# Attention with a gated FFN on eight cores: output products ahead of the sums with v, and the first batch's spread over two steps of three

## Chip, cores and metric

The kernel runs on the 8 cores of one Trainium2 chip. Each core works on 2 of the 16 sequences and the cores exchange nothing. The metric is the device time in microseconds (us) of the slowest core, as the median of several executions. The profile is of one execution, on its slowest core (core 7 here).

## The reference, cut to what matters

```python
xn = layernorm(x)                               # x: 16 x 1024 x 256
query = heads(ct_q @ Wu_q) + heads(rope(ct_q @ Wq_r))      # 16 heads of 16
key   = heads(ct_kv @ Wu_k) + heads(rope(xn @ Wk_r))
value = heads(ct_kv @ Wu_v)
attn = softmax(einsum('bhqd,bhkd->bhqk', query, key) / scale)
out  = einsum('bhqk,bhkd->bhqd', attn, value)   # 16 x 16 x 1024 x 1024 weights
s = out @ Wo + Wo_b
g = silu(ffn(xn))                               # two layers with ternary weights
return x + s * g
```

## The kernel before

A first part (up to some 138 us) makes queries, keys, values and nearly all of the gate g. The attention stage follows. Its instructions are written out in one order for each engine and synchronised by semaphores; every engine takes its own in order.

The stage has 8 groups G of four heads, 4 for each of a core's 2 batches b, and a group has 16 steps s: 2 halves of the queries (512 each) by 8 key blocks (128 each). A step of the whole stage has the number n = 16 G + s, 0 to 127. In step n

- TensorE makes the score products of the step (line 1758, tile `scores`, four matmuls on 49 of each 64 rows; a ring of three pairs of banks);
- ScalarE takes two exps of 1024 columns (line 1898, tile `probs`, two buffers);
- TensorE makes `pv(n - 1)` (line 1738, tile `sums`, eight records that run four at a time): the exps of the step before, times v and a column of ones. It waits for these exps. Eight steps add up in one bank, `sums`, which VectorE then copies out (line 1921, `evacuate`, in the steps with s = 8 and s = 0), and the next `pv` waits for that copy.

The copied sums go through DMAs (from SyncE's queue) into `o` (unnormalised heads) and `den_s` (the sums of the exps). Two groups, 8 heads, fill one half k of `o`. VectorE normalises this half in four chunks of 256 queries (`normalise`, lines 1939, 1943, 1946; it signals `o_ready`).

Then come the output products, `out @ Wo`: for each batch b and half k there are 8 tiles t of 128 queries, and each tile is made in two halves of 128 columns by `piece(b, k, t, half)` (line 1775, tile `shared`, two TensorE records each). There is one bank for them. So the first half of a tile waits until VectorE has read the tile before (`y_free`) and for its chunk (`o_ready`). When the second half is done, VectorE multiplies the tile with the gate (line 1993, `gated`, signals `y_free`) and adds it to the residual (line 1995). The first result of a batch waits also for GpSimd's bias adds (line 2097).

The table `FIRST_PIECE` gives for each (b, k) the step of the first half and a pace: half number i of that projection comes in step first + i * pace // 2. Pace 2 puts one into every step, pace 3 one into two of three steps. For the last (b, k) only four tiles, on 64 rows, are made this way; the others come in `finish`. In the function `group` VectorE's order within one step is: `evacuate`, then `add_part` of a tile that ends in this step, then `normalise`.

Of the kernel before, what the change touches and what calls it, by code (L numbers as in the profile page):

```python
# [40 lines left out]
NG = H // GH  # L41
# [9 lines left out]
STEPS = GH * QT // HEAD_TILES  # L51
# [153 lines left out]
def build_program(nc, x, pack0, pack1, pack2, buv, wo, bo, wup, wdn, cos, sin, eye16, out):  # L205
# [5 lines left out]
    with ExitStack() as ctx:  # L211
# [71 lines left out]
        with ExitStack() as part2:  # L283
            attend(nc, sem, part2, block, scores16, repeat, finished, B, x, wo, bo, pack0, v_ones, gate, half_scale,
                   qk_max, shared, scores, sums, out, rest=rest)
# [3 lines left out]
        with ExitStack() as part3:  # L289
            def sem3(name):  # L290
                return part3.enter_context(nc.semaphore(name + "_exact"))

            def sb3(name, shape, dt=F32):
                return part3.enter_context(nc.sbuf_tensor(name + "_exact", shape, dt))

            attend(nc, sem, part3, block, Scores(nc, sem3, sb3, True, thirds_d, B), repeat, finished, B, x, wo, bo,
                   pack0, v_ones, gate, half_scale, qk_max, shared, scores, sums, out, thirds)
# [1185 lines left out]
def attend(nc, semaphore, ctx, block, sc, repeat, finished, B, x, wo, bo, eye, v_ones, gate, half_scale, qk_max, shared,  # L1483
# [80 lines left out]
    def ahead(G, s):  # L1564

        u = G * STEPS + s + LEAD
        return u // STEPS, u % STEPS
# [5 lines left out]
    def part_number(b, k, t):  # L1573

        if b == B - 1 and k == KD - 1:
            return TILES * (KD * b + k) + (t - LATE if t >= LATE else t + LATE)
        return TILES * (KD * b + k) + t


    FIRST_PIECE = {(b, 0): ((b * NG + 3) * STEPS + 8, 2) for b in range(B - 1)}  # L1580
    FIRST_PIECE |= {(b, 1): ((b + 1) * NG * STEPS + 14, 3) for b in range(B - 1)}
    FIRST_PIECE |= {(B - 1, 0): ((G_ALL - 2) * STEPS + 7, 2), (B - 1, 1): ((G_ALL - 1) * STEPS + 7, 2)}
    FIRST_CHUNKS = (5, 8, 10, 12)
    pieces = {}
    for (b, k), (first, pace) in FIRST_PIECE.items():
        tiles = range(LATE, TILES) if (b, k) == (B - 1, KD - 1) else range(TILES)
# [4 lines left out]
    def parts_before(n):  # L1591

        return sum(half for m, all_of in pieces.items() if m < n for b, k, t, half in all_of)
# [16 lines left out]
    def chunk_count(b, k, t):  # L1610

        ends = b == B - 1 and k == KD - 1
        if not ends:
            return NCH * (KD * b + k) + t * P // CHUNK + 1
        return NCH * (KD * b + k) + (t * P // CHUNK + HALF_CHUNKS) % NCH + 1
# [95 lines left out]
    def _(pe):  # L1711
        def wait_for_stack(G, u):
            if u == 0:
                pe.wait_ge(sc.stack_loaded[G % NG], 16 * sc.STACK_DMAS * (G // NG + 1))

        def maxima_products(G, u, t):

            g, j, qt = G % NG, u * HEAD_TILES // QT, u * HEAD_TILES % QT + t
            rows, col = sc.rows(j, False), j // sc.pack
            queries = sc.stack["q"][rows, g, col, qt * P:(qt + 1) * P]  # L1720
            for c in range(sc.sampled):
                index = (G * STEPS + u) * UNIT + sc.sampled * t + c
                if index:

                    pe.wait_ge(max_free, index)
                nc.tensor.matmul(for_max[:, 0:P], queries, sc.stack["k"][rows, g, col, c * P:(c + 1) * P],
                                 start=True, stop=True).then_inc(max_full, 1)

        def pv(n):

            G, s = n // STEPS, n % STEPS
            b, g = G // NG, G % NG
            pe.wait_ge(exp_done, 2 * n + 2)
            if s % KT == 0 and n:

                pe.wait_ge(evacuated, n // KT)
            for j in range(GH):
                last = nc.tensor.matmul(sums[32 * j:32 * j + 32], v_ones[:, b, s % KT, g * GH + j], probs[:, s % 2, j],  # L1738
                                        start=(s % KT == 0), stop=(s % KT == KT - 1))
            last.then_inc(pv_done, 1)  # L1740

        def score_products(n, i):

            G, s = n // STEPS, n % STEPS
            g = G % NG
            if 2 * n + i >= RING:

                pe.wait_ge(exp_done, 2 * n + i + 1 - RING)
            elif not exact and 2 * n + i < 2:

                rest["pair_banks_read"](pe)
            elif not exact:
                rest["hidden_banks_read"](pe)
            queries = slice(s // KT * BT, (s // KT + 1) * BT)
            for r in range(2):

                rows, col = sc.rows(2 * i + r), (2 * i + r) // sc.pack
                mm = nc.tensor.matmul(scores[:, slot(G, s, i), r],  # L1758
                                      sc.stack["k"][rows, g, col, s % KT * P:(s % KT + 1) * P],
                                      sc.stack["q"][rows, g, col, queries], start=True, stop=True)  # L1760
            mm.then_inc(st_full, 1)

        def piece(b, k, t, half):
            number = part_number(b, k, t)
            rows = PLACED_ROWS if (b, k) == (B - 1, KD - 1) else slice(0, P)
            if number == 0 and half == 0:
                pe.wait_ge(weights_loaded, 32)
                if not exact:
                    rest["last_down_read"](pe)
            if number and half == 0:  # L1770

                pe.wait_ge(y_free, number)
            pe.wait_ge(o_ready, chunk_count(b, k, t))
            columns = slice(half * P, (half + 1) * P)
            mm = nc.tensor.matmul(projected[:, columns], o[rows, k, t * P:(t + 1) * P], wo_s[rows, k, columns],  # L1775
                                  start=True, stop=True)
            if half:
                mm.then_inc(y_full, 1)

        def group(G):  # L1780
            b, g = G // NG, G % NG
            if exact:
                pe.wait_ge(sc.shift_loaded, 16 * sc.SHIFT_DMAS * (G + 1))
            else:
                pe.wait_ge(sc.stack_loaded[g], 16 * sc.STACK_DMAS * (b + 1))
                pe.wait_ge(sc.group_shift_loaded[g], 16 * sc.SHIFT_DMAS * (b + 1))
            for s in range(STEPS):
                n = G * STEPS + s
                ahead_G, u = ahead(G, s)
                more = exact and ahead_G < G_ALL  # L1790
                if more:
                    wait_for_stack(ahead_G, u)
                if n or exact:
                    for i in range(2):
                        if exact or (n, i) != (1, 0):
                            score_products(n, i)
                if more:
                    if parts_before(n) and n - 1 in pieces:

                        pe.wait_ge(y_free, parts_before(n))  # L1800
                    for t in range(HEAD_TILES):
                        maxima_products(ahead_G, u, t)
                if not exact and n == 0:
                    score_products(1, 0)
                    continue
                if not exact and G == 0 and s % 2:
                    if n == 1:
                        rest["shared_read"](pe)
                    sc.sampled_products(nc, pe, shared[:], 1, s // 2)
                if not exact and SUM_STEP <= n < SUM_STEP + NT:  # L1810
                    rest["last_sum"](n - SUM_STEP)
                for pair, first in enumerate(DOWN_STEPS):
                    if not exact and (n - first) % 2 == 0 and first <= n < first + 2 * KF:
                        rest["last_down"](pair, (n - first) // 2)
                if not exact and n == 1:
                    rest["sums_and_values_ready"](pe)
                if n:
                    pv(n - 1)
                if more and n in pieces:

                    pe.wait_ge(max_free, (ahead_G * STEPS + u + 1) * UNIT)
                for what in pieces.get(n, ()):
                    piece(*what)

        def first_half(t):

            pe.wait_ge(o_ready, chunk_count(B - 1, KD - 1, t))
            nc.tensor.matmul(last_tile(t), o[:, KD - 1, t * P:(t + 1) * P], wo_s[:, KD - 1], start=True, stop=True
                             ).then_inc(y_full, 1)
# [345 lines left out]
```

## Time and profile before

| | |
|---|---|
| median of 3 runs | 403.6 us (403.28 to 404.07) |
| the profiled execution | 403.63 us, its span 401.7 us |
| spans of the eight cores | 399.6 to 401.7 us |
| mean granted clock of TensorE | 0.986 |
| TensorE, ScalarE busy | 374.6 us, 339.6 us |
| exps of the attention stage | 256, from 138.4 us on |
| output products, TensorE records | 112, mean 326 ns |

The span runs from the first to the last instruction of the core; the execution's own time lies 1.9 us above it. "Busy" is the time in which an engine had an instruction running. A row of the timeline merges instructions of a kind that follow each other; what stands in brackets at its end is the idle time ahead of it and what ended it.

### The profile page before, as it was taken

Reading aid. Unit: us, or ns where it says so; the run is one execution under the profiler, and the core shown is the slowest. Engines: PE = TensorE matmul, PEld = TensorE weight load, DVE = VectorE, ACT = ScalarE, POOL = GpSimd, SP = SyncE. Lnnn points to the kernel's source line nnn. Section 1 sums busy time; section 2 is a strip of 40 time slices with the busy share of each in tenths; the row PEclk is TensorE's granted clock in tenths of the full one; section 3 lists DMA queues with packets and bytes.
Section 4 is the critical chain, followed back from the end, with each engine's and each line's share of the span. In section 5 each row is a group of like instructions: output and inputs, shape, how many; then the busy total and the mean of one; then the engine's idle time right before and its main releaser. Section 6 shows DMA issues by size and latency. Waiting matters only on the chain.

```text
span 401.7 us, 6574 instructions; the slowest of 8 cores (399.6 to 401.7 us)
## 1 busy us (share of the span) xinstructions
PE 374.6 (93%) x2446; PEld 143.4 (36%) x2446; DVE 203.9 (51%) x340; ACT 339.6 (85%) x426; POOL 127.7 (32%) x117
## 2 busy tenths in 40 slices
PE   8898999999999599999989998999899999999991
PEld 8544656566556111222212222222122222222340
DVE  3899988878788812200024402136622124936563
ACT  2469888688645989999999999999999999999930
POOL 5067998968645700044800001000000630000012
PEclk9999999999999879999999999999999999999998
DMA  7867314544713320033042043033035223011103
GB/s 170 226 203 184 81 52 159 103 111 154 135 28 108 108 47 7 2 56 106 2 81 52 0 77 57 0 52 83 2 54 121 64 46 111 2 33 22 28 1 113
DMA packets 24439, 30.53 MB, mean 76 GB/s; under 512 B 5104, under 2 KB 17200, under 8 KB 24400
## 3 DMA queue, kind: packets, MB, share of 16 engines
q1 hardware_dynamic: 24400, 30.04, 30.8%
q8 instruction: 21, 0.34, 0.4%
q14 instruction: 18, 0.15, 0.2%
HBM read 15.50 MB, written 10.55 MB: 65 GB/s over the span
## 4 chain that ended last, share of the span: by engine, by line
PE 74%; ACT 12%; issue 6%; DVE 4%; DMA 1%; POOL 1%; SPq 0%; ACTq 0%; POOLq 0%; DVEq 0%
PE sums L1738 28%; PE scores L600 15%; PE scores L1758 13%; ACT probs L1898 9%; PE shared L1775 6%; PE shared L664 3%; PE sums L664 3%; PE shared L794 2%; DMA x_s<-in_x 1%; PE shared L168 1%; PE scores L168 1%; DVE raw L1921 1%; PE scores L594 1%; PE scores L674 1%; ACT h_parts L938 1%
## 5 line engine op out<-in xcount | busy, mean ns | idle before, releaser
L1898 ACT ACTIVATE probs<-scores 128x1024 f32<-128x1024 f32 x256 | 241.8, 1035 | 4.2 <-PE scores L1758 1.9
L1738 PE MATMUL sums<-probs,v_ones 128*32 128x512 f32 x1024 | 137.9, 611 | 8.3 <-ACT probs L1898 6.4
L1758 PE MATMUL scores<-stack_q,stack_k 49*128 49x512 f16 x512 | 81.1, 384 | 4.8 <-DVE v_ones L1135 1.8
L1921 DVE COPY raw<-sums 128x512 f32<-128x512 f32 x16 | 11.1, 691 | 61.8 <-PE sums L1738 61.8
L1758 PEld LDWEIGHTS scores<-stack_q,stack_k 49*128 49x128 f16 x512 | 16.5, 94 | 72.6 <-ACT probs L1898 57.7
L1738 PEld LDWEIGHTS sums<-probs,v_ones 128*32 128x32 f32 x1024 | 20.6, 108 | 61.0 <-ACT probs L1898 56.2
L1993 DVE TENSOR_TENSOR gated<-shared,gate_s 128x256 f32<-128x256 f32 x28 | 11.8, 422 | 58.0 <-PE shared L1775 58.0
L917 ACT ACTIVATE scores<-scores 128x512 f32<-128x512 f32 x32 | 18.8, 588 | 26.4 <-PE scores L600 26.3
L600 PE MATMUL scores<-yT,wup_t 128*128 128x512 f16 x128 | 32.9, 379 | 1.0 <-DVE h_parts L1089 0.7
L1775 PEld LDWEIGHTS shared<-wo_s,o 128*128 128x128 f32 (+1 forms) x112 | 16.6, 187 | 47.0 <-issue 43.6
L2093 POOL TENSOR_TENSOR gated_bias<-gate_s,bo_s 128x1024 f32<-128x1024 f32 x4 | 9.5, 2370 | 74.6 <-DMA x_r<-in_x 74.3
L600 PE MATMUL scores<-xT,pack 128*128 128x512 f32 x60 | 27.9, 596 | 2.0 <-DVE xT L1078 2.0
L1943 DVE RECIPROCAL den_s<-den_s 128x256 f32<-128x256 f32 (+1 forms) x16 | 28.0, 1752 | 0.6
L1775 PE MATMUL shared<-wo_s,o 128*128 128x128 f32 (+1 forms) x112 | 27.3, 326 | 0.0
L2112 POOL TENSOR_TENSOR x_r<-x_r,probs 128x512 f32<-128x512 f32 x3 | 3.8, 1266 | 66.2 <-DVE probs L1980 66.2
L600 PE MATMUL scores<-ct,pack 128*128 128x512 f32 x48 | 24.2, 596 | 0.0
L1089 DVE TENSOR_TENSOR h_parts<-scores,h_parts 128x512 f16<-128x512 f32 x32 | 21.9, 684 | 4.2 <-ACT h_parts L938 3.6
L2079 POOL TENSOR_TENSOR gate_s<-gate_s,half_scale 128x1024 f32<-128x1024 f32 x4 | 7.5, 1893 | 44.0 <-DVE gate_s L1150 44.0
L600 PEld LDWEIGHTS scores<-yT,wup_t 128*128 128x128 f16 x128 | 12.2, 98 | 18.2 <-issue 7.9
L938 ACT CAST h_parts<-scores 128x512 f16<-128x512 f32 x32 | 18.5, 579 | 0.0
L1343 POOL TENSOR_TENSOR ms_rms<-ms_mean,halfs 128x4 f32<-128x4 f32 x4 | 4.1, 1018 | 45.3 <-DVE ms_mean L1156 45.3
L175 DVE TENSOR_REDUCE maxima<-shared 128x16 f32<-128x512 f32 x8 | 5.5, 693 | 20.1 <-PE shared L168 20.1
(159 smaller groups left out, 478.7 us busy)
## 6 DMA issues: line engine op xcount, KB each, us to landing
stack_q<-q_halves SPq DMA_DIRECT2D x48, 64.0 KB, 2.3
stack_k<-k_halves SPq DMA_DIRECT2D x48, 64.0 KB, 2.4
q_full<-rot_q SPq DMA_DIRECT2D x4, 512.0 KB, 3.9
k_full<-rot_k SPq DMA_DIRECT2D x4, 512.0 KB, 4.2
x_r<-in_x SPq DMA_DIRECT2D x4, 512.0 KB, 5.8
out<-x_r SPq DMA_DIRECT2D x8, 256.0 KB, 2.8
den_s<-raw SPq DMA_DIRECT2D x28, 64.0 KB, 2.3
o<-raw SPq DMA_DIRECT2D x28, 64.0 KB, 2.3
```

The costliest lines, as they stand in the source:

```text
L600: last = nc.tensor.matmul(out, w, m, start=(j == 0), stop=(j == len(pairs) - 1))
L664: last = nc.tensor.matmul(out, h_parts[:, i, f, t * P:(t + 1) * P], c["wdn"][:, f], start=(f == 0 and i == 0 and t % 2 == 0), stop=(f == K ...
L917: nc.scalar.activation(h, h, ACT.Gelu).then_inc(gelu_done, 1)
L938: nc.scalar.copy(h_parts[:, 0, f], h).then_inc(hhi_ready, 1)
L1089: nc.vector.tensor_tensor(h_parts[:, 1, f], region("up", m, f), h_parts[:, 0, f], ALU.subtract).then_inc(rd["up"], 1)
L1738: last = nc.tensor.matmul(sums[32 * j:32 * j + 32], v_ones[:, b, s % KT, g * GH + j], probs[:, s % 2, j], start=(s % KT == 0), stop=(s % K ...
L1758: mm = nc.tensor.matmul(scores[:, slot(G, s, i), r], sc.stack["k"][rows, g, col, s % KT * P:(s % KT + 1) * P], sc.stack["q"][rows, g, col, ...
L1775: mm = nc.tensor.matmul(projected[:, columns], o[rows, k, t * P:(t + 1) * P], wo_s[rows, k, columns], start=True, stop=True)
L1898: nc.scalar.activation(probs[:, n % 2, 2 * i:2 * i + 2], scores[:, slot(0, n, i)], ACT.Exp, scale=SCORE_SCALE).then_inc(exp_done, 1)
L1921: nc.vector.tensor_copy(raw[:, G % 2, half * BT:(half + 1) * BT], sums[:]).then_inc(evacuated, 1)
L1943: nc.vector.reciprocal(den[rows, k, at], den[rows, k, at]).then_inc(rden_ready, 1)
L1993: nc.vector.tensor_tensor(to, projected, gate[:, b, t // NT, t % NT], ALU.mult).then_inc(y_free, 1)
```

## The change

Two of the four entries of the table change: the products of batch 0, first half of `o`, begin in step 55 (one in two of three steps) where they began in step 56 (one in each); those of its second half begin in 79 where they began in 78. And `group` of TensorE calls the pieces of a step ahead of `pv(n - 1)` where it called them behind it. The kernel's other path (`exact`, in thirds), which these inputs do not take, changes alike.

```diff
-    FIRST_PIECE = {(b, 0): ((b * NG + 3) * STEPS + 8, 2) for b in range(B - 1)}
-    FIRST_PIECE |= {(b, 1): ((b + 1) * NG * STEPS + 14, 3) for b in range(B - 1)}
+    FIRST_PIECE = {(b, 0): ((b * NG + 3) * STEPS + 7, 3) for b in range(B - 1)}
+    FIRST_PIECE |= {(b, 1): ((b + 1) * NG * STEPS + 15, 3) for b in range(B - 1)}
     FIRST_PIECE |= {(B - 1, 0): ((G_ALL - 2) * STEPS + 7, 2), (B - 1, 1): ((G_ALL - 1) * STEPS + 7, 2)}
...
                 if not exact and n == 1:
                     rest["sums_and_values_ready"](pe)
-                if n:
-                    pv(n - 1)
                 if more and n in pieces:
 
                     pe.wait_ge(max_free, (ahead_G * STEPS + u + 1) * UNIT)
                 for what in pieces.get(n, ()):
                     piece(*what)
+                if n:
+                    pv(n - 1)
```

The steps of the halves, before and after (b, k in brackets): (0, 0) 56 to 71, one each; now 55, 56, 58, 59 and so on to 77. (0, 1) 78, 79, 81, 82 and so on to 100; now 79, 80, 82, 83 and so on to 101. (1, 0) 103 to 118 and (1, 1) 119 to 126, one each, as before.

TensorE where the products of batch 0 begin, before (scores of step 55, then its `pv(54)`, then step 56):

```order
L1758 MATMUL scores<-stack_q,stack_k 128x512 x4
L1738 MATMUL sums<-probs,v_ones 32x512 x4
L1758 MATMUL scores<-stack_q,stack_k 128x512 x4
L1738 MATMUL sums<-probs,v_ones 32x512 x4
L1775 MATMUL shared<-wo_s,o 128x128
L1758 MATMUL scores<-stack_q,stack_k 128x512 x4
L1738 MATMUL sums<-probs,v_ones 32x512 x4
L1775 MATMUL shared<-wo_s,o 128x128
L1758 MATMUL scores<-stack_q,stack_k 128x512 x4
```

The same place in the changed kernel, again from the scores of step 55:

```order
L1758 MATMUL scores<-stack_q,stack_k 128x512 x4
L1775 MATMUL shared<-wo_s,o 128x128
L1738 MATMUL sums<-probs,v_ones 32x512 x4
L1758 MATMUL scores<-stack_q,stack_k 128x512 x4
L1775 MATMUL shared<-wo_s,o 128x128
L1738 MATMUL sums<-probs,v_ones 32x512 x4
L1758 MATMUL scores<-stack_q,stack_k 128x512 x4
L1738 MATMUL sums<-probs,v_ones 32x512 x4
L1758 MATMUL scores<-stack_q,stack_k 128x512 x4
L1775 MATMUL shared<-wo_s,o 128x128
```

The product of a step has moved from behind the sums to ahead of them, and step 57 has none. In batch 1 the products keep their steps and only change sides. TensorE in steps 103 to 105, before, from the scores of 103:

```order
L1758 MATMUL scores<-stack_q,stack_k 128x512 x4
L1738 MATMUL sums<-probs,v_ones 32x512 x4
L1775 MATMUL shared<-wo_s,o 128x128
L1758 MATMUL scores<-stack_q,stack_k 128x512 x4
L1738 MATMUL sums<-probs,v_ones 32x512 x4
L1775 MATMUL shared<-wo_s,o 128x128
L1758 MATMUL scores<-stack_q,stack_k 128x512 x4
L1738 MATMUL sums<-probs,v_ones 32x512 x4
L1775 MATMUL shared<-wo_s,o 128x128
```

In the changed kernel, from the scores of 103:

```order
L1758 MATMUL scores<-stack_q,stack_k 128x512 x4
L1775 MATMUL shared<-wo_s,o 128x128
L1738 MATMUL sums<-probs,v_ones 32x512 x4
L1758 MATMUL scores<-stack_q,stack_k 128x512 x4
L1775 MATMUL shared<-wo_s,o 128x128
L1738 MATMUL sums<-probs,v_ones 32x512 x4
L1758 MATMUL scores<-stack_q,stack_k 128x512 x4
L1775 MATMUL shared<-wo_s,o 128x128
```

Here the second half of tile 0 (step 104) now precedes `pv(103)`, and the first half of tile 1 (step 105) precedes `pv(104)`. VectorE's order at step 104 is the same in both kernels: the copy, which waits for `pv(103)`, then the read of tile 0:

```order
L1946 TENSOR_TENSOR o<-o,den_s 128x256 [waits heads_placed1,heads_placed0,rden_ready]
L1921 COPY raw<-sums 128x512 [waits den_placed0,heads_placed0,pv_done]
L1993 TENSOR_TENSOR gated<-shared,gate_s 128x256 [waits res_ready,bias_added,y_full]
L1995 TENSOR_TENSOR x_r<-x_r,gated 128x256 [waits y_free]
L1939 TENSOR_REDUCE den_max<-den_s 128x1 [waits den_placed1,den_placed0]
```

Nothing moved on VectorE here; what moved is TensorE's `pv(103)`, for which its copy waits.

## Rows read from the trace of the kernel before

**Rows 1.** The page's first lines.

```profile
span 401.7 us, 6574 instructions; the slowest of 8 cores (399.6 to 401.7 us)
## 1 busy us (share of the span) xinstructions
PE 374.6 (93%) x2446; PEld 143.4 (36%) x2446; DVE 203.9 (51%) x340; ACT 339.6 (85%) x426; POOL 127.7 (32%) x117
```

**Rows 2.** Timeline, steps 58 and 59: start us, duration us, engine, line, operation.

```profile
250.25 0.60 PE L1758 MATMUL scores<-stack_q,stack_k 49*128 49x512 f16 x4
250.68 1.02 ACT L1898 ACTIVATE probs<-scores 128x1024 f32<-128x1024 f32 x1
250.78 1.06 PE L1738 MATMUL sums<-probs,v_ones 128*32 128x512 f32 x8
251.78 0.49 PE L1775 MATMUL shared<-wo_s,o 128*128 128x128 f32 x2
252.20 0.61 PE L1758 MATMUL scores<-stack_q,stack_k 49*128 49x512 f16 x4
```

**Rows 3.** Timeline of TensorE, sums of steps 74, 75 and 89.

```profile
283.69 1.06 PE L1738 MATMUL sums<-probs,v_ones 128*32 128x512 f32 x8 [0.23 <-ACT probs L1898]
285.52 1.07 PE L1738 MATMUL sums<-probs,v_ones 128*32 128x512 f32 x8 [0.23 <-ACT probs L1898]
...
312.43 1.06 PE L1738 MATMUL sums<-probs,v_ones 128*32 128x512 f32 x8 [0.26 <-ACT probs L1898]
```

**Rows 4.** Timeline, sums of steps 54, 101, 119, 127; last exp of 101.

```profile
245.03 1.06 PE L1738 MATMUL sums<-probs,v_ones 128*32 128x512 f32 x8 [0.52 <-ACT probs L1898]
...
334.55 1.02 ACT L1898 ACTIVATE probs<-scores 128x1024 f32<-128x1024 f32 x1
335.62 1.07 PE L1738 MATMUL sums<-probs,v_ones 128*32 128x512 f32 x8 [0.28 <-ACT probs L1898]
...
370.61 1.06 PE L1738 MATMUL sums<-probs,v_ones 128*32 128x512 f32 x8
...
385.63 1.06 PE L1738 MATMUL sums<-probs,v_ones 128*32 128x512 f32 x8 [0.78 <-ACT probs L1898]
```

**Rows 5.** Timelines of TensorE and VectorE around the copy of step 24.

```profile
184.95 0.61 PE L794 MATMUL shared<-wdn_t,h_parts 128*128 128x256 f16 x4
185.49 1.07 PE L1738 MATMUL sums<-probs,v_ones 128*32 128x512 f32 x8
186.63 0.69 DVE L1921 COPY raw<-sums 128x512 f32<-128x512 f32 x1 [10.27 <-PE sums L1738]
187.46 1.07 PE L1738 MATMUL sums<-probs,v_ones 128*32 128x512 f32 x8 [0.37 <-DVE raw L1921]
```

**Rows 6.** Timeline of GpSimd: the last bias add of batch 0.

```profile
195.74 2.36 POOL L2097 TENSOR_TENSOR x_r<-x_r,gated_bias 128x1024 f32<-128x1024 f32 x1 [0.18 <-POOL gated_bias L2093]
```

**Rows 7.** Timelines: the product of step 100, the chunk normalised in step 101.

```profile
332.78 0.49 PE L1775 MATMUL shared<-wo_s,o 128*128 128x128 f32 x2
...
336.33 0.42 DVE L1946 TENSOR_TENSOR o<-o,den_s 128x256 f32<-128x256 f32 x1
```

**Rows 8.** Timeline, sums of 103, copy, and read of tile 0, batch 1.

```profile
339.40 1.06 PE L1738 MATMUL sums<-probs,v_ones 128*32 128x512 f32 x8
...
340.54 0.69 DVE L1921 COPY raw<-sums 128x512 f32<-128x512 f32 x1 [3.78 <-PE sums L1738]
...
341.14 0.41 DVE L1993 TENSOR_TENSOR gated<-shared,gate_s 128x256 f32<-128x256 f32 x1
```

**Rows 9.** Timelines: sums of 124 and 125, read of the tile of 124.

```profile
380.06 1.06 PE L1738 MATMUL sums<-probs,v_ones 128*32 128x512 f32 x8
380.55 0.41 DVE L1993 TENSOR_TENSOR gated<-shared,gate_s 128x256 f32<-128x256 f32 x1
...
381.90 1.06 PE L1738 MATMUL sums<-probs,v_ones 128*32 128x512 f32 x8
```

**Rows 10.** Timeline of TensorE, step 16.

```profile
170.11 0.38 PE L780 MATMUL shared<-ones_s,gate_s 128*128 128x1 f32 x2
170.42 1.06 PE L1738 MATMUL sums<-probs,v_ones 128*32 128x512 f32 x8
```

## Prediction, made before the changed kernel ran

> **What bounds the kernel now.** I read first the page: TensorE (PE) is busy 93% of the 401.7 us, ScalarE (ACT) 85% [rows 1], and neither share tells which of them sets the pace in the attention stage, where the change lies. So I went on to the timeline of TensorE there, step by step. A step n of the program is one key block of four heads: its score products, its two exps on ScalarE, and the sums with v of step n-1. I call a half output product (two TensorE records) a product. There are 56: the first projection of batch 0 has 16 (steps 56 to 71, one each), its second has 16 (78 to 100, two of three steps), the first of batch 1 has 16 (103 to 118, one each), the last has 8 (119 to 126, one each, on 64 rows).
>
> Two paces alternate. In a step with a product TensorE has no gap [rows 2]: scores 0.53 us, sums 1.00, product 0.42, together 1.95. Without one it waits for the exps: the sums start 0.23 late "<-ACT", and sums follow sums by 1.83 us (283.69, 285.52, [rows 3]). That is ScalarE's pace, two exps of 0.917. TensorE's own work in such a step is 1.53. So a product costs 0.12 where it runs in every step, and two of three steps could be free: three steps hold 3 x 1.53 + 2 x 0.42 = 5.43 us of TensorE against 3 x 1.83 = 5.50 of ScalarE. They aren't free before: behind the sums a product delays the next scores, and the 0.26 us of idle ahead of a free step's sums (312.43, [rows 3]) can't be used by it. In the stretch from the sums of step 54 to those of step 101 the 47 steps take 335.62 - 245.03 = 90.59 us [rows 4], at ScalarE's pace they would take 47 x 1.833 = 86.15. From step 101 to the last sums (step 127) it is 385.63 - 335.62 = 50.01.
>
> **The change, part one: the spread of batch 0 and the new place.** No instruction is added or removed; the products and their two waits stand ahead of the sums of n-1. Products of batch 0 are now in two of three steps from 55 to 101. The place ahead of the sums is where TensorE waits for the exps anyway. How late may scores be before ScalarE starves? An exp ends 1.45 us after its scores start (scores 250.25, exp 250.68 + 1.02, [rows 2]), and exps end 0.917 apart, so scores may start as late as 0.54 before the last exp's end. The sums of two steps ago start 0.05 behind their exp (334.55 + 1.02, 335.62, [rows 4]) and the scores 1.00 behind them, so the slack is 1.833 - 0.54 - 1.05 = 0.25 us. Two products in a row use 2 x 0.12 = 0.24 and the step without one gives 0.30 back. So this stretch runs at ScalarE's pace, just.
>
> Two places break it. The sums' one bank is copied out by VectorE (DVE) at each eighth step, and the next sums wait: sums 185.49, copy 186.63 to 187.32, next sums 187.46 [rows 5], so 1.97 from sums to sums, 0.14 over the pace. Where a product pair lies on steps 55, 56 and 79, 80 and no product in 57 and 81, this 0.14 joins 0.24 and the next pair's 0.24 with no step of recovery between: 0.49 or so less the slack of 0.25 makes 0.25 lost, twice 0.50. Other copies (steps 64, 72, 88, 96) add some 0.02 to 0.03 each, 0.10. The stretch then takes 86.15 + 0.60 = 86.75: **a gain of 3.84 us**. The first product, at step 55, has its room in the 0.52 us that TensorE stands ahead of the sums of 54 [rows 4], and the adds of the bias, which VectorE's first result waits for, end at 198.1 [rows 6].
>
> **Part two: what the new place costs in batch 1, whose steps are unchanged.** The first product of a tile waits until VectorE has read the one before it (`y_free`) and until its part of o is normalised (`o_ready`). Both are on TensorE's in-order stream, so whatever waits holds the sums and the next scores behind it, and ScalarE with them.
>
> (a) Step 103 needs o's first chunk, normalised in step 101 behind the last result of batch 0. From a tile's second product to that chunk: 336.33 + 0.42 - 332.78 = 3.97 us [rows 7]. Before, the last product was in step 100, now it is in 101: three steps became two. I take 0.12 from VectorE's end to TensorE's start. Between the products in 101 and 103 TensorE has 0.42 + 1.00 + 0.53 + 1.00 + 0.53 = 3.48 and about 0.1 of waiting, so it stands 0.5 us. Sums of 101 to sums of 102: 1.00 + 0.53 + 0.5 + 0.42 = 2.47, 1.83 before: +0.62 or so.
>
> (b) At steps 104, 112 and 120, VectorE's stream has the copy of the bank ahead of the read of the tile that ends in that step, and the copy waits for the sums of n-1. Now these sums come behind the product, not ahead of it. The copy starts 1.14 behind the sums' start (339.40, 340.54), the tile's read 0.60 later (341.14) for 0.41 [rows 8]: y_free comes 2.15 behind the sums, with 0.12 again 2.27. TensorE wants to start the next tile's product 1.00 + 0.53 = 1.53 behind the same sums. **It stands 0.74 us**, where before it would have done 1.00 more of sums first. The latency of 0.12 isn't in a row for this pair; exp to sums shows 0.05, copy to sums 0.14 [rows 4, 5]: 0.67 to 0.76. All of batch 1's products run with TensorE as the bound, so this is time lost.
>
> Sums of 101 to sums of 119: before 370.61 - 335.62 = 34.99 [rows 4]. After: +0.62 at 103, +0.74 at 105 and again at 113, 2.10 together; against that, both of the products in steps 119 and 120 now lie in the stretch, and with a product on 64 rows, which runs partly beside the scores, sums follow sums by 1.84 (380.06, 381.90, [rows 9]) and not by 1.95 and 1.89: -0.16. **+1.94**.
>
> (c) The last projection: VectorE normalises a chunk in step 123, which waits for DMAs started by the copy at step 120, so its later work hangs on the sums of 119 by a fixed time: the tile's read starts at 380.55 for 0.41 [rows 9], 10.35 behind the sums at 370.61. The product of step 125 needs it. It used to stand behind the sums of 124 and just fitted. Now: 10.35 + 0.12 + 0.31 for the product (its step of 1.84 less the 1.53) puts the sums of 124 at 10.78, scores of 126 at 11.78, and from there 1.45 + 3 x 0.917 + 0.05 = 4.25 to the last sums, 16.03 in all, against 385.63 - 370.61 = 15.02: **+1.01**. The 0.74 at step 121 is inside this.
>
> **The price of a product in the new place.** No row shows one between scores and sums. From both sides: two matmuls with the same f32 weights and one column stand there for 170.42 - 170.11 = 0.31 us [rows 10]; the four f16 ones of the second layer take 185.49 - 184.95 = 0.54 [rows 5]. I take 0.42, its old price: the one-column pair plus two streams of 128 columns.
> In its old place the product came behind matmuls that write 32 columns each and ahead of scores on half the rows; now it is the reverse. The Trainium skill, TensorEngine Tiling (Array Packing), Key Properties, says that changing the tiling mode drains the engine. Each order has three changes of mode in such a step, so by that rule the price stays; were one more drain paid, the third rival would be the outcome.
>
> **Sum:** -3.84 + 1.94 + 1.01 = -0.89 us. The profiled execution took 403.63 (span 401.7 and 1.9 around it), and the median of the runs is 403.6: 403.63 - 0.89 = 402.74, which I round up to **402.8 us** since the small waits I left out all lengthen it. The end of the kernel behind the last sums is unchanged.
>
> **Rivals.**
> 1. The waits on y_free don't bite (the copy is not what VectorE stands on, or its delay is absorbed). For it: before, TensorE waited for VectorE's read nowhere by more than 0.1. Against it: the order of VectorE's stream. Then -0.74 twice and -1.0 in (c): about -3.3, 400.3 us.
> 2. The opposite side, one mechanism: the product queue in batch 0 isn't hidden, because 0.25 us of slack is too little. Each pair of products then costs about what it costs now, the gain of 3.84 is gone, and the stands of batch 1 remain: +3.0, 406.6 us. It decides from the point where the pair's lag is above 0.25, which my 0.24 is close to; half of it gives +1.1, 404.7.
> 3. A product costs 0.54 in the new place. Batch 0: three steps hold 5.67, 1.89 each, 47 x 1.89 = 88.8, a gain of 1.8 only; batch 1 adds 0.12 x 17 = 2.0, the end 0.3: -1.8 + 3.0 + 2.3 = +3.5, 407.1 us.
> 4. The stands are there but shorter (0.67, the 0.31 price): -0.3 for four stands and -0.11 x 17: 400.6 us; only the first of these alone: 402.5.
>
> **How the numbers follow.** Forecast with its own range 402.2 to 403.4: 0.55. Rival 1 or 4 wholly or in good part: 0.25, of which some 0.1 lies below 401.4. Rival 2, mostly in part: 0.14. Rival 3: 0.06. Rival 2 in full and rival 3, 0.1 together, lie above 404.4 (half of rival 2 is 404.7, a third 404.1). The range of 401.4 to 404.4 leaves these 0.2 out. What a measurement can tell from no change here is 0.2%, 0.8 us, and the forecast lies on that border: its 0.55 splits into 0.26 faster and 0.29 same. Rivals 1 and 4 add 0.24 faster and 0.01 same, rival 2 0.05 same (in small part) and 0.09 slower, rival 3 0.06 slower: faster 0.50, same 0.35, slower 0.15.
>
> **What would show it.** Right: steps 58 to 101 at 1.83 us with the sums waiting for ACT or for nothing, exps without gaps but near 58 and 82; TensorE's products waiting for "DVE gated" in steps 105, 113, 121 and 125, some 0.7 each, and for "DVE o" in 103; sums of 54 to 101 in 86.8 us, of 101 to 127 in 53.0. Wrong: a product's place costing other than 0.42, or the copy not ahead of the read.

## The result

The changed kernel takes 402.19 us (median of 10 runs, 401.5 to 403.2) against 403.33 (10 runs): the ratio is 0.9967, with a 95% interval of 0.9957 to 0.9977. By the ratio that is 1.33 us (0.9 to 1.7) less, where 0.8 was forecast; the two medians differ by 1.14. A second set of runs on another occasion gave 0.9967 again (0.9955 to 0.998). In a few executions of any kernel here some cores run at a clearly lower granted clock and the time is 5 to 14% longer: the ratios and intervals leave these out, the medians of a set count them.

The page hardly shows it. The profiled execution of the changed kernel took 403.20 us; its slowest core is core 5, and TensorE and ScalarE are as busy as in [rows 1]:

```profile
span 401.4 us, 6574 instructions; the slowest of 8 cores (398.5 to 401.4 us)
...
PE 374.2 (93%) x2446; PEld 143.9 (36%) x2446; DVE 204.8 (51%) x340; ACT 336.8 (84%) x426; POOL 127.9 (32%) x117
```

The marks of [rows 4] show it: the sums of steps 54, 101, 119 and 127 on the timeline of TensorE.

```profile
245.17 1.07 PE L1738 MATMUL sums<-probs,v_ones 128*32 128x512 f32 x8
...
332.26 1.06 PE L1738 MATMUL sums<-probs,v_ones 128*32 128x512 f32 x8
...
368.86 1.06 PE L1738 MATMUL sums<-probs,v_ones 128*32 128x512 f32 x8
...
384.76 1.06 PE L1738 MATMUL sums<-probs,v_ones 128*32 128x512 f32 x8 [0.77 <-ACT probs L1898]
```

| stretch (sums to sums) | before | forecast | after, core 5 | after, all cores |
|---|---|---|---|---|
| 54 to 101 | 90.59 | 86.75 | 87.09 | 86.82 to 87.14 |
| 101 to 119 | 34.99 | 36.93 | 36.60 | 36.59 to 36.64 |
| 119 to 127 | 15.02 | 16.03 | 15.90 | 15.40 to 16.02 |
| 54 to 127 | 140.60 | 139.71 | 139.59 | 139.05 to 139.59 |

The last column comes from the eight cores' own timelines. Before, the cores agree within 0.02 us in every stretch; the mean of the last line after is 139.31, 1.30 under before, close to the 1.33 of the whole time. Batch 0 gives 3.5 to 3.8 us and batch 1 takes 2 to 2.6 back.

**Where it came from.** TensorE at the start of the products, in the changed kernel; in [rows 4] it stood 0.52 us ahead of the sums of 54:

```profile
244.58 0.49 PE L1775 MATMUL shared<-wo_s,o 128*128 128x128 f32 x2
245.17 1.07 PE L1738 MATMUL sums<-probs,v_ones 128*32 128x512 f32 x8
246.17 0.61 PE L1758 MATMUL scores<-stack_q,stack_k 49*128 49x512 f16 x4
246.71 0.49 PE L1775 MATMUL shared<-wo_s,o 128*128 128x128 f32 x2
247.13 1.06 PE L1738 MATMUL sums<-probs,v_ones 128*32 128x512 f32 x8
...
249.10 1.07 PE L1738 MATMUL sums<-probs,v_ones 128*32 128x512 f32 x8 [0.37 <-DVE raw L1921]
```

The first product lies in the idle time. The second shows the price in the new place: 0.54 behind the start of the scores, as sums are, and 0.42 to the sums. Sums follow sums by 1.96, then, over the copy, by 1.97 with the idle time put down to "DVE raw". These are the lag of two products and of a copy that the prediction joined. Set against an even pace of 1.833 us from step 54 on, the sums are 0.50 us late at step 58 and then come back to 0.25 to 0.28 behind each pair; behind the pair of 79, 80 and its copy they are 0.90 late at step 82 and come back to 0.65 to 0.68, up to step 95. So the first place cost 0.27 and the second 0.40, where twice 0.25 and 0.10 for the other copies were forecast.

**Where it went.** Steps 103 to 105 in the changed kernel, timelines of TensorE and VectorE. Its product of step 103 is the first row, of 104 the third, of 105 the last but one:

```profile
334.33 0.46 PE L1775 MATMUL shared<-wo_s,o 128*128 128x128 f32 x2 [0.46 <-DVE o L1946]
334.72 0.16 PEld L1738 LDWEIGHTS sums<-probs,v_ones 128*32 128x32 f32 x8
...
336.25 0.49 PE L1775 MATMUL shared<-wo_s,o 128*128 128x128 f32 x2
336.67 1.06 PE L1738 MATMUL sums<-probs,v_ones 128*32 128x512 f32 x8
337.80 0.69 DVE L1921 COPY raw<-sums 128x512 f32<-128x512 f32 x1 [3.62 <-PE sums L1738]
338.41 0.41 DVE L1993 TENSOR_TENSOR gated<-shared,gate_s 128x256 f32<-128x256 f32 x1
338.88 0.49 PE L1775 MATMUL shared<-wo_s,o 128*128 128x128 f32 x2 [0.60 <-DVE gated L1993]
339.30 1.06 PE L1738 MATMUL sums<-probs,v_ones 128*32 128x512 f32 x8
```

VectorE's two intervals are those of [rows 8]: copy 1.13 behind the start of the sums, read 0.61 behind the copy. But the sums are now those that come behind the product of 104, and the product of 105 waits for the read: sums to sums takes 339.30 - 336.67 = 2.63 us, 0.68 more than 1.95. What waited for whom, in total, in the window from 240 to 388 us (us, times, longest):

```profile
PE shared L1775 <- DVE gated L1993: 2.6, 4, 0.7
PE sums L1738 <- ACT probs L1898: 1.0, 2, 0.8
PE sums L1738 <- DVE raw L1921: 1.0, 3, 0.4
PE shared L1775 <- DVE o L1946: 0.5, 1, 0.5
```

The same window before:

```profile
PE sums L1738 <- ACT probs L1898: 5.6, 18, 0.8
```

TensorE's sums waited 18 times for ScalarE there; now twice. That idle time is used up. New are three waits for the copy of the bank (steps 56, 80 and 96) and the products' waits for VectorE, at the four steps named (105, 113, 121, 125) and at 103.

### The profile page after: what moved, and what is told of

Its sections match the earlier page's. It is cut to its first block, busy times and chain, and to the rows that moved or that the text cites. A ratio compares the mean times of both kernels' runs of the same rounds, so it can differ in the third digit from the quotient of the medians.

```text
span 401.4 us, 6574 instructions; the slowest of 8 cores (398.5 to 401.4 us)
## 1 busy us (share of the span) xinstructions
PE 374.2 (93%) x2446; PEld 143.9 (36%) x2446; DVE 204.8 (51%) x340; ACT 336.8 (84%) x426; POOL 127.9 (32%) x117
## 4 chain that ended last, share of the span: by engine, by line
PE 73%; ACT 8%; issue 7%; DVE 7%; DMA 2%; SPq 1%; POOL 1%; DVEq 0%; ACTq 0%; POOLq 0%
PE sums L1738 28%; PE scores L600 15%; PE scores L1758 13%; ACT probs L1898 5%; PE shared L1775 5%; PE shared L664 3%; PE sums L664 3%; PE shared L794 2%; DVE raw L1921 1%; DMA x_s<-in_x 1%; PE shared L168 1%; SPq L1642 1%; PE scores L168 1%; DMA o<-raw 1%; PE scores L594 1%
## 5 line engine op out<-in xcount | busy, mean ns | idle before, releaser
L1898 ACT ACTIVATE probs<-scores 128x1024 f32<-128x1024 f32 x256 | 239.1, 1043 | 5.9 <-PE scores L1758 4.7
L1758 PE MATMUL scores<-stack_q,stack_k 49*128 49x512 f16 x512 | 78.7, 384 | 4.8 <-DVE v_ones L1135 1.8
L1758 PEld LDWEIGHTS scores<-stack_q,stack_k 49*128 49x128 f16 x512 | 15.0, 94 | 113.7 <-ACT probs L1898 102.2
```

The costliest lines, as they stand in the source:

```text
L1758: mm = nc.tensor.matmul(scores[:, slot(G, s, i), r], sc.stack["k"][rows, g, col, s % KT * P:(s % KT + 1) * P], sc.stack["q"][rows, g, col, ...
L1898: nc.scalar.activation(probs[:, n % 2, 2 * i:2 * i + 2], scores[:, slot(0, n, i)], ACT.Exp, scale=SCORE_SCALE).then_inc(exp_done, 1)
```

## The experiments

All times are against runs of the kernel before on the same chip. Stage times are sums to sums in the profiled execution, as above.

**Order alone.** The steps of batch 0 are set back, the products stay ahead of the sums:

```diff
-    FIRST_PIECE = {(b, 0): ((b * NG + 3) * STEPS + 7, 3) for b in range(B - 1)}
-    FIRST_PIECE |= {(b, 1): ((b + 1) * NG * STEPS + 15, 3) for b in range(B - 1)}
+    FIRST_PIECE = {(b, 0): ((b * NG + 3) * STEPS + 8, 2) for b in range(B - 1)}
+    FIRST_PIECE |= {(b, 1): ((b + 1) * NG * STEPS + 14, 3) for b in range(B - 1)}
```

> The products stand ahead of the sums as in the changed kernel, but batch 0 keeps the old steps (one in each of 56 to 71, then 78 to 100). My theory: 16 steps with a product in each stay at TensorE's 1.95 us, the two-of-three stretch behind them falls to ScalarE's 1.83; sums of 54 to 101 in about 88.2 us (90.6 before, 86.8 changed), sums of 101 to 127 as in the changed kernel, some 52.0 with the stands of 105, 113, 121, 125 (step 103 has none: the last product of batch 0 is in 100). Together 0.3 to 0.4 us under before. Rival, the steps make the gain and the new place is only loss: 54 to 101 at 90.6, 2 us slower than before.

Measured: ratio 0.9997 (0.9983 to 1.0011), no difference. Its sums of 54 and 101 are these; 88.25 us lie between them, where 88.2 was expected:

```profile
246.78 1.06 PE L1738 MATMUL sums<-probs,v_ones 128*32 128x512 f32 x8 [0.52 <-ACT probs L1898]
...
335.03 1.06 PE L1738 MATMUL sums<-probs,v_ones 128*32 128x512 f32 x8 [0.23 <-ACT probs L1898]
```

101 to 119 takes 36.09, 119 to 127 15.4 to 16.1. The order by itself gains 2.34 us in batch 0, 1.8 of it behind step 79, in the two-of-three stretch that was there before. It loses 1.1 us from 101 to 119 and 0.4 to 1.1 behind that. What is left in the stage, 0.1 to 0.9 us over the cores, is too little for these runs to tell from nothing.

**Steps alone.** The new steps, with the products behind the sums as before:

```diff
+                if n:
+                    pv(n - 1)
...
                 for what in pieces.get(n, ()):
                     piece(*what)
-                if n:
-                    pv(n - 1)
```

> Batch 0 in two of three steps from 55 to 101, but the products stay behind the sums. My theory: behind the sums the spread gains nothing, since a free step's idle time cannot be used: sums of 54 to 101 at about 91.0 us (90.6 before), a short stand of 0.3 at step 103 for the chunk, no stand at 105, 113, 121, 125; 0.5 to 0.8 us slower than before. Rival, the spread alone makes the gain (the new place is only loss): 54 to 101 at some 87 us and 3 us faster than before.

Measured: ratio 1.003 (1.0019 to 1.0041), 1.2 us slower, more than the 0.5 to 0.8 expected; the stage from 54 to 127 takes 141.31 to 141.55 on the cores, 0.7 to 0.9 over before. The rest, 0.3 to 0.5 us, isn't in the stage: the span of the middle core, halfway between the fourth and the fifth of the eight, has risen by 0.75 us only (median over the runs, 402.05 against 401.3). It is the slowest core of each run that is later still. A free step followed by one with a product, on its timeline of TensorE:

```profile
257.53 0.61 PE L1758 MATMUL scores<-stack_q,stack_k 49*128 49x512 f16 x4
258.42 1.07 PE L1738 MATMUL sums<-probs,v_ones 128*32 128x512 f32 x8 [0.28 <-ACT probs L1898]
259.41 0.49 PE L1775 MATMUL shared<-wo_s,o 128*128 128x128 f32 x2
```

TensorE stands 0.28 us and then has a product to make, which the scores behind it wait for. The same product ahead of the sums would have used the 0.28. The spread gains only with the new place, and the two parts don't add up: -0.1 and +1.2 apart, -1.3 together.

**VectorE reads the tile ahead of the copy.**

```diff
+                for of, k, t, half in pieces.get(G * STEPS + s, ()):
+                    if half:
+                        add_part(of, k, t)
                 if s == KT:
                     evacuate(G, 0)
                 if s == 0 and G:
                     evacuate(G - 1, 1)
-                for of, k, t, half in pieces.get(G * STEPS + s, ()):
-                    if half:
-                        add_part(of, k, t)
```

> The changed kernel, with VectorE's read of a finished tile ahead of its copy of the sums' bank in the steps where both fall together. My theory (the copy holds the read): the stands at 105, 113 and 121 go, 101 to 119 falls from 36.6 to 35.3 us, the one at 103 stays, and 125 stays too, since that one hangs on the chunk and its DMAs, so 119 to 127 stays at 15.4 to 16.0. 1.3 us under the changed kernel, 2.5 under before. Rival, the loss of batch 1 is the price of a product between scores and sums (a drain of the array): 101 to 119 stays at 36.6 and the time does not move.

In the stage it went as expected: 101 to 119 takes 35.32 us on seven cores (35.28 on one), and of four waits for the read one is left, the one at 125, now 1.4 long since the one at 121 no longer takes a part of it:

```profile
PE shared L1775 <- DVE gated L1993: 1.4, 1, 1.4
...
PE shared L1775 <- DVE o L1946: 0.5, 1, 0.5
```

The 1.3 us at 105 and 113 were therefore VectorE's order: the products there had come ahead of the sums that the copy waits for, and the read stood behind the copy. The stands at 103 and 125 have other causes (the chunks). The whole time did not follow: the ratio is 0.9967 (0.995 to 0.9983), 1.3 us and not 2.5 under before. The profiled execution took 401.61 us, but the runs spread from 400.9 to 403.9. The spans by core show that the forecast 2.5 is there on most cores: the middle core is at 398.3 to 399.1 us in every run, before at 400.8 to 401.8 (medians 398.75 and 401.3). It is single cores that are late, in four of the runs at 401.6 to 402.1 with a granted clock of 0.974 to 0.976 where most others have 0.98 to 0.99. No such run was profiled, so where on the core this happens stays open there. In four other profiled executions the core that ended last can be followed: order alone, steps alone, batch 1 later and chunk 0 sooner. It began the sums of 54 at 246.2 to 247.0 us, the other cores at 243.9 to 245.8, and from there to the sums of 127 it took at most 0.3 us more than the median of the others. Most of its lateness had come ahead of the stretch that this change touches.

**Batch 1 one step later.**

```diff
-    FIRST_PIECE |= {(B - 1, 0): ((G_ALL - 2) * STEPS + 7, 2), (B - 1, 1): ((G_ALL - 1) * STEPS + 7, 2)}
+    FIRST_PIECE |= {(B - 1, 0): ((G_ALL - 2) * STEPS + 8, 2), (B - 1, 1): ((G_ALL - 1) * STEPS + 8, 2)}
```

> The changed kernel, with all products of batch 1 one step later (104 to 119, 120 to 127), so that no tile ends in a step with a copy and the chunk of step 101 has a step more. My theory: no stand at 103, 105, 113, 121 and 125, but a new one at 106, some 1.3 us, because VectorE normalises chunk 1 (step 104, 2.7 us) ahead of the read of the first tile (now step 105). 101 to 119 at 36.1 us (36.6 changed), 119 to 127 at 14.6 (15.4 to 16.0 changed): 1.3 to 1.9 us under the changed kernel. Rival, VectorE's order does not matter and only the copies' steps do: 101 to 119 at 34.8, 3 us under the changed kernel. Rival, the price is the place: nothing moves.

Measured: ratio 0.9923 (0.9909 to 0.9937), 3.1 us under before and so 1.8 under the changed kernel's 1.3; 36.14 and 14.56 us for the two stretches. The new stand is at step 106 as expected. VectorE copies, normalises chunk 1 (340.14, o at 341.93) and only then reads the tile:

```profile
341.93 0.42 DVE L1946 TENSOR_TENSOR o<-o,den_s 128x256 f32<-128x256 f32 x1
342.27 0.42 DVE L1993 TENSOR_TENSOR gated<-shared,gate_s 128x256 f32<-128x256 f32 x1
...
342.74 0.49 PE L1775 MATMUL shared<-wo_s,o 128*128 128x128 f32 x2 [1.21 <-DVE gated L1993]
```

**Later, and chunks behind the reads.** This kernel has the edit above and

```diff
-                if g == 2 and s in FIRST_CHUNKS:
-                    normalise(b, 0, FIRST_CHUNKS.index(s))
+                in_order = FIRST_CHUNKS if b < B - 1 else (5, 9, 11, 13)
+                if g == 2 and s in in_order:
+                    normalise(b, 0, in_order.index(s))
```

> As the run with batch 1 one step later, and VectorE normalises its chunks 1 to 3 in the steps 105, 107 and 109, behind the reads of the tiles that end there. My theory (the stand at 106 was the read behind a chunk): no stand for a read at all, 101 to 119 at 34.8 us (36.1 without this), 119 to 127 stays at 14.6: 4.4 us less than before in the stage from 54 to 127, and with it some 399 us. Rival, the stand at 106 comes of the shift itself: 101 to 119 stays at 36.1. If stands near the end also make single cores slow in some runs, the spread of the runs should be as narrow as before's here.

Measured: 34.86 and 14.56 us, 136.25 from 54 to 127 on all cores, 4.35 under before. The ratio is 0.9909 (0.989 to 0.9927), 3.7 us faster than before (medians 400.19 against 404.02), and not at the expected 399; together with the version of batch 1 in the old place (below), with which it can't be told apart, it is the fastest kernel found. Between the sums of 101 and those of 119 lie 17 products, 16 on 128 rows and one on 64, as before, all of them now ahead of the sums, and the stretch takes 34.86 us where it took 34.99. So a product's place has no price of its own; its price was the stands. In its waits no product stands in the list:

```profile
PE sums L1738 <- ACT probs L1898: 1.2, 3, 0.8
PE sums L1738 <- DVE raw L1921: 0.7, 2, 0.4
PE scores L1758 <- ACT probs L1898: 0.2, 1, 0.2
```

The runs still spread from 399.2 to 401.2, by 2.0 us (before, 27 runs of the first set: 1.7). So the part of the expectation on a narrow spread missed, and stands near the end are not shown to be what makes single cores late; the next kernel, with all four of them, spread by only 1.1.

**Chunk 0 one step sooner.** The changed kernel with the same line, but (4, 8, 10, 12):

> The changed kernel, with chunk 0 of batch 1 normalised in step 100 (ahead of the last tile of batch 0) and not in step 101. My theory: the stand of 0.5 at step 103 goes, those of 105, 113, 121, 125 stay; 101 to 119 at 36.1 us (36.6 changed), nothing else moves, 0.5 under the changed kernel. Rival, the chunk's data (the DMAs of the copy in step 96) set that time and not VectorE's order: the stand stays or grows and VectorE waits for a DMA in step 100.

Measured: ratio 0.9953 (0.9939 to 0.9966), an interval that overlaps with the changed kernel's, so the time alone doesn't tell them apart. The stage does: 101 to 119 takes 36.09 to 36.10, 0.54 under the changed kernel's. TensorE's wait for "DVE o" is gone from its list. Both theories had a point: VectorE now waits a little for the copy's DMAs, but that is hidden, since the tile of step 101 is read right behind it:

```profile
330.83 0.42 DVE L1946 TENSOR_TENSOR o<-o,den_s 128x256 f32<-128x256 f32 x1 [0.39 <-DMA o<-raw]
```

**Old place in batch 1.** From step 102 on the sums come first again:

```diff
+                if n and n >= (B - 1) * NG * STEPS + 38:
+                    pv(n - 1)
                 for what in pieces.get(n, ()):
                     piece(*what)
-                if n:
+                if n and n < (B - 1) * NG * STEPS + 38:
                     pv(n - 1)
```

> The changed kernel up to step 101; from step 102 on the products stand behind the sums again. My theory: it keeps the gain of batch 0 and gives the loss of batch 1 back: sums of 54 to 101 at 86.8, 101 to 119 at 35.0, 119 to 127 at 15.0 as before, 3.8 us under before. Rival, the loss of batch 1 comes from arriving there sooner (chunk, DMAs, bias adds) and not from the place: 101 to 119 stays near 36.6 and the time near the changed kernel's.

Measured: ratio 0.9907 (0.9891 to 0.9923), medians 400.32 us against 404.02, the 3.8 us that were expected. Its marks (sums of 54, 101, 119, 127) put 86.83, 34.99 and 15.02 us between them, the first as in the changed kernel, the others as in [rows 4]:

```profile
244.66 1.06 PE L1738 MATMUL sums<-probs,v_ones 128*32 128x512 f32 x8
...
331.49 1.06 PE L1738 MATMUL sums<-probs,v_ones 128*32 128x512 f32 x8
...
366.48 1.07 PE L1738 MATMUL sums<-probs,v_ones 128*32 128x512 f32 x8
...
381.50 1.06 PE L1738 MATMUL sums<-probs,v_ones 128*32 128x512 f32 x8 [0.78 <-ACT probs L1900]
```

Gain and loss are two things that can be had apart.

**The changed kernel again.**

> The changed kernel itself once more, on the same chip as the three others: 1.2 to 1.5 us under before, stage times 86.8 to 87.1, 36.6, 15.4 to 16.0.

Measured: ratio 0.9967 (0.9955 to 0.998), 402.7 us against 404.02 on that chip. Its stage times on the cores: 86.82 to 86.84, 36.63 to 36.64, 15.45 to 16.22. The last reaches 0.2 over the expected 16.0. The late copy of step 96, on three cores in the first profile of this kernel, is on none here.

## Why the prediction was right, and where its sizes were off

The direction, the causes of gain and loss and the places of the waits were right; the net is a small difference of large terms, and it came out at -1.3 where -0.8 was forecast (the sum gave -0.89). Step by step:

- **Gain of batch 0, 3.84 forecast.** Measured 3.77 on five cores and 3.45 to 3.51 on three. The lag of pair and copy at steps 57 and 81 showed. What was missed is on the three cores: VectorE's copy of step 96 is late there, behind an add that fell beside a bias add on GpSimd (below).
- **Step 103, +0.62 forecast.** Sums of 101 to sums of 102: 334.72 - 332.26 = 2.46 on core 5, where 2.47 was forecast (its terms give 2.45) and 1.83 was before. The run with chunk 0 sooner takes exactly this away.
- **Steps 105 and 113, +0.74 each.** 0.68 each: TensorE starts 0.06 behind VectorE's end (338.41 + 0.41, 338.88), and the term used 0.12. The bounds were 0.67 and 0.76. With VectorE's order turned about, the pair vanishes: 36.63 to 35.32.
- **Products on 64 rows, mis-sized.** The step was "sums follow sums by 1.84". In the new place they follow by 1.75: the product starts 0.44 behind the scores, partly beside them, and takes 0.31.

```profile
366.35 0.60 PE L1758 MATMUL scores<-stack_q,stack_k 49*128 49x512 f16 x4
366.79 0.38 PE L1775 MATMUL shared<-wo_s,o 64*128 64x128 f32 x2
367.10 1.07 PE L1738 MATMUL sums<-probs,v_ones 128*32 128x512 f32 x8
...
368.86 1.06 PE L1738 MATMUL sums<-probs,v_ones 128*32 128x512 f32 x8
```

  In the old place such a product and its scores together took 0.84 to 0.97, and in the new one they take 0.75. For steps 119 and 120 that is 0.18; with the 0.12 of the two stands 0.3, so +1.64 where +1.94 was forecast (measured +1.61 on core 5).
- **The end, +1.01 forecast.** Measured +0.88 on core 5 and +0.38 to +1.00 over the cores. The step that failed is "by a fixed time". The chain is there: the product of 125 waits for a read, and that for a chunk whose data are on their way. But their arrival varies, and VectorE stood for the second DMA:

```profile
378.27 0.43 DVE L1946 TENSOR_TENSOR o<-o,den_s 128x256 f32<-128x256 f32 x1 [1.42 <-DMA o<-raw]
378.62 0.42 DVE L1993 TENSOR_TENSOR gated<-shared,gate_s 128x256 f32<-128x256 f32 x1
...
379.09 0.48 PE L1775 MATMUL shared<-wo_s,o 64*128 64x128 f32 x2 [0.74 <-DVE gated L1993]
379.50 1.06 PE L1738 MATMUL sums<-probs,v_ones 128*32 128x512 f32 x8
```

  The read starts 378.62 - 368.86 = 9.76 behind the sums of 119, where [rows 4, 9] had given 9.94. There VectorE had stood for the first DMA (den_s) alone; the second had landed by then. Two smaller terms went opposite ways: TensorE starts 0.05 behind the read's end (0.12 forecast), and the product behind a stand takes 0.41 to the sums (0.31 forecast).
- **Price of a product in the new place, 0.42.** 0.42 (246.71 to 247.13); its bounds of 0.31 and 0.54 weren't needed. The Trainium skill's rule on the drain (TensorEngine Tiling (Array Packing), Key Properties) was weighed by counting changes of mode, three in either order; the rows agree with that count, since the step with a product keeps its 1.95, but whether a drain is part of it no run here shows.
- **The rivals.** The waits on the read did bite (1); the slack of 0.25 us held but for the two places foreseen (2); and the place cost 0.42 and not 0.54 (3). The first part of the fourth is what happened: stands of 0.68 where it had 0.67, and its 402.5 lies nearer to the measured 402.19 than the forecast does. Its second part, a price of 0.31, came true for products on 64 rows only.

The forecast of 402.8 lay 0.6 us above the measured 402.19. Of this, 0.27 is the start: the median before was 403.6 in three runs and is 403.33 in ten. The rounding up added 0.06. In the stage, as a mean of the eight cores, the gain was 0.18 smaller than forecast (3.66), the stretch from 101 to 119 cost 0.31 less (1.63) and the end 0.27 less (0.74): 1.30 in all for 0.89. That the net came as near as this owes something to luck, since the errors partly cancel, and the measured time lies just under the forecast's own range of 402.2 to 403.4.

## What to carry to other kernels

In these runs, work in TensorE's queue ahead of a wait filled the wait and work behind it did not (86.83 us for batch 0's stretch against 91.0 to 91.2, with the same steps). But moving an instruction ahead of another also makes everything that hangs on the other come later against it: ask which engine reads this instruction's result, and whether that engine stands on the one that was passed. When two engines' paces nearly agree (1.83 and 1.95 us here), spread the surplus so that its mean fits, and then check the slack of the worst run of steps and not the mean. A net of two large terms of opposite sign calls for a version that has only the gain.

## What the runs showed of the hardware

VectorE's add of two SBUF tiles was held by a GpSimd operation of the same time until just behind its end, on the slowest core of the changed kernel (timelines of GpSimd and VectorE):

```profile
319.82 2.37 POOL L2097 TENSOR_TENSOR x_r<-x_r,gated_bias 128x1024 f32<-128x1024 f32 x1 [0.18 <-POOL gated_bias L2093]
...
319.96 2.52 DVE L1995 TENSOR_TENSOR x_r<-x_r,gated 128x256 f32<-128x256 f32 x1
322.40 0.68 DVE L1921 COPY raw<-sums 128x512 f32<-128x512 f32 x1
```

2.52 us where the median of this operation is 0.42, and the copy of step 96 behind it came late; sums to sums was 323.23 - 320.99 = 2.24 there where 1.97 is usual. In the kernel before it happened too (up to 2.49 us on this core), in a step where no copy stood right behind it. The Trainium skill, GPSIMD Engine Reference, Specifications and Key points, says that GpSimd shares its SBUF interfaces with VectorE and contends with VectorE instructions that have two SBUF inputs. The rows agree: the add has two. The read of the tile, with one input in PSUM, isn't held. On core 0 of the same execution it ran wholly beside a GpSimd operation and kept its 0.42, while the add behind it took 0.98, to 0.28 behind the end of that operation:

```profile
317.66 2.37 POOL L2093 TENSOR_TENSOR gated_bias<-gate_s,bo_s 128x1024 f32<-128x1024 f32 x1 [0.18 <-POOL x_r L2097]
318.87 0.42 DVE L1993 TENSOR_TENSOR gated<-shared,gate_s 128x256 f32<-128x256 f32 x1 [3.65 <-PE shared L1775]
319.33 0.98 DVE L1995 TENSOR_TENSOR x_r<-x_r,gated 128x256 f32<-128x256 f32 x1
```

A product on 64 rows costs 0.22 us in a step (1.75 less 1.53) and one on 128 rows 0.42. It starts 0.44 behind its scores and not 0.54, and the sums follow it by 0.31; where it starts behind a stand, with no scores running, they follow by 0.41 (379.09, 379.50). The times fit a product that runs in part beside scores also made on half the rows; no run tests this reading by itself.
